# The rebuilt tower, its patches loaded on ScalarE's queue: residuals turned raw, roots in diagonals

## The chip, the cores and the metric

One Trainium2 chip; the program runs on all eight of its cores, each with two of the sixteen images. The metric is the device time in microseconds (us) of the slowest core, from launch to end. Each core has TensorE (PE: matmuls; PEld is its weight load), VectorE (DVE), ScalarE (ACT), GpSimd (POOL) and SyncE (SP, which here only issues DMA transfers). The engines run their own instruction lists and meet through semaphores. SBUF is the on-chip memory of 128 partitions, PSUM the eight banks that TensorE writes.

## What is computed

All in fp32, for 16 images of 3x96x96, in patches of 16x16: 36 tokens of 768 numbers.

```python
h = patches @ W.T + b + pos                             # 768 -> 256
# block 0: linear attention, 16 heads of 16
q, k = relu(q) + 1e-6, relu(k) + 1e-6                   # q, k, v = layernorm(h) @ qkv_w.T + qkv_b
h += (q . cumsum(k v) / q . cumsum(k)) @ out_w.T + out_b
# block 1: quantised feed-forward part
xq = round(127 x / max|x|) ; wq = clip(round(w / mean|w|), -1, 1)
h += bit_linear(silu(depthwise_conv3(bit_linear(layernorm(h), w1))), w2)   # 256 -> 1024 -> 256
# block 2: causal attention, rotated q and k, relative positions
s  = q . k + q . rel[k - q] ; p = softmax(causal(s / 4))
h += (p . v + p . rel[k - q]) @ w_o.T
# block 3: feed-forward part with eight LoRA experts, two of them picked for each token
x = layernorm(h)
h += x @ base_w.T + base_b + 2 * sum_e gate_e * (x @ A_e @ B_e)
```

## The kernel before

A core has NI=2 images of L=36 tokens, so TOK=72 rows; where an image must start at a partition of its own they stand at 0 and 64 (SLOT), in ROWS=100 rows. The 256 features D are KD=2 columns of P=128. There are no loops over tiles: the program is one pass through the four blocks, written out by hand as one list for each engine, with a semaphore for each hand-over. So the order of the work is the order in which each engine's list is written, and there is nothing that could reorder it.

- **Loads.** `load` (L234) issues the transfers on SyncE's queue one after the other: `x_in` (patches), four parts of the embedding weights `tokw` (`TOKW_PARTS`), positions, constants by partition (`cols`) and by row (`rows`), the projections of block 0 (`qk0`, `v0`), the quantised weights `w1` in two halves, `o0`, `w2` (1 MB in one transfer), then the weights of blocks 2 and 3.
- **Fillers.** `keep_clock(b, n)` (L304) puts n matmuls of zeros, 128x512 in bf16, on TensorE. The constants `WARM_...` set how many stand at each wait.
- **Block 0.** Embedding matmuls (L324), an addition of positions on VectorE, layernorm, turn to columns (`columns`, transposes), projections (`feature_product`, L285); the scores (L360) use queries copied by ScalarE into two half-masked forms (`q0_eo`), and behind them stand the values product (L370), the division, the turn to columns (L377) and the output projection (L385).
- **Quantised weights.** ScalarE sums absolute values (`absolute`, L559); `weight_sum` (L315) adds over partitions on TensorE; VectorE makes the scale; GpSimd multiplies and rounds (L688, by adding and so dropping the low bits); VectorE and, for three eighths of `w1`, GpSimd (L692) clip; ScalarE subtracts the rounding constant and writes bf16 (`unbias`, L553). In `weight_sum(6, (2,))` TensorE waits for the sum over all of `w2` ahead of the output projection of block 0.
- **Block 1.** First product in two halves of four columns (L410), the three taps of the convolution as ScalarE, GpSimd and VectorE passes in SBUF, silu, rounding, second product (L427).
- **Block 2.** Rotated queries and keys, distance scores q . rel (L443), which go to DRAM (`qr_stored`) and come back skewed (`rel_in`); the scores themselves (L452) go the same way (`zs_in`), to serve for the sum over distances. VectorE adds, masks and subtracts the greatest, ScalarE takes exponentials (`ph`, `zh`), TensorE turns them (`turn`, L471) and weighs the values (L491).
- **Block 3.** Layernorm, then router, LoRA and base products, two biases through matmuls with a row of ones, the gate, output.
- **Roots.** Each layernorm takes its root on ScalarE (L536), whose tables of functions (Sqrt, Silu, Exp) are loaded in between (L548).

## Time and profile before

| | us |
|---|---|
| median of the two runs | 73.59 (72.95 to 74.23) |
| profiled execution, its own time | 72.95 |
| span of that execution, slowest core (core 5) | 71.2 |
| spans of all eight cores | 68.8 to 71.2 |
| TensorE matmul busy | 58.8 (83%) |
| VectorE busy | 35.6 (50%) |
| ScalarE busy | 29.8 (42%) |
| GpSimd busy | 18.3 (26%) |

The time has 1.75 us outside of the span. TensorE's busy time holds 30.0 us of fillers. The parts of the profile read below are the chain of waits (what the last instruction was waiting for, followed back), the timeline of single instructions, and a table by stretch, whose borders are the ends of steps that everything later needs.

### The profile page before, as it was taken

How to read it: one execution, taken by the hardware profiler on the slowest of the kernel's cores; microseconds unless marked ns; L12 is line 12 of the kernel's file. 1: busy time of each engine (PE TensorE's matmuls, PEld its weight loads, DVE VectorE, ACT ScalarE, POOL GpSimd, SP SyncE). 2: the span in 40 equal slices, each digit the busy share in tenths (PEclk: the TensorE clock that was granted, in tenths of full speed). 3: DMA queues.
4: the chain of work that ended last, by engine and by line, in shares of the span. 5: the costliest groups of instructions: out<-in, count | busy, mean ns of one | idle time of the engine just before them, and what ended most of it. 6: DMA issues, size and time to landing. Idle time of an engine off the chain costs nothing.

```text
span 71.2 us, 1132 instructions; the slowest of 8 cores (68.8 to 71.2 us)
## 1 busy us (share of the span) xinstructions
PE 58.8 (83%) x406; PEld 31.6 (44%) x406; DVE 35.6 (50%) x124; ACT 29.8 (42%) x62; POOL 18.3 (26%) x32
## 2 busy tenths in 40 slices
PE   5987999958699999999876969949908999979930
PEld 2321533943562744463233628537303575528520
DVE  0000255422373738969997544922249994352620
ACT  5200002089283147959888020276200679063110
...
GB/s 0 246 120 253 314 249 168 222 417 441 387 308 337 86 50 52 11 5 0 0 0 0 9 0 0 0 36 153 154 107 0 0 0 9 0 0 0 0 0 41
DMA packets 3379, 7.43 MB, mean 104 GB/s; under 512 B 365, under 2 KB 1405, under 8 KB 3246
## 3 DMA queue, kind: packets, MB, share of 16 engines
...
HBM read 6.51 MB, written 0.86 MB: 103 GB/s over the span
## 4 chain that ended last, share of the span: by engine, by line
PE 32%; DMA 20%; DVE 17%; ACT 14%; SPq 7%; issue 6%; DVEq 0%
DMA w_sb<-in_w 12%; PE psum L304 10%; SPq L234 6%; DMA distance_scores<-qr_sb 4%; DMA rel<-distance_scores 4%; ACT L548 4%; PE psum L471 3%; PE psum L385 3%; DVE stats L726 2%; PE psum L370 2%; PE psum L443 2%; DVE sc L915 2%; ACT tap_here L600 2%; PE psum L505 2%; PE psum L315 1%
## 5 line engine op out<-in xcount | busy, mean ns | idle before, releaser
L304 PE MATMUL psum<-const-float32-0.0 128*128 128x512 bf16 x105 | 30.0, 428 | 2.9 <-DVE sc L915 2.1
L304 PEld LDWEIGHTS psum<-const-float32-0.0 128*128 128x128 bf16 x105 | 10.5, 107 | 15.4 <-issue 5.0
L548 ACT ACT_TABLE_LOAD x6 | 7.7, 1283 | 1.5 <-PEq L1053 0.7
L536 ACT ACTIVATE std<-mv,eps_col 72x1 f32<-72x1 f32 x4 | 1.2, 297 | 14.3 <-DVE mv L727 14.3
L688 POOL TENSOR_SCALAR w_sb<-w_sb,winv 128x2048 f32<-128x2048 f32 x2 | 3.9, 1968 | 8.7 <-DVE winv L764 8.6
L324 PE MATMUL psum<-tokw_sb,x_sb 128*72 128x256 f32 x12 | 4.0, 477 | 1.0 <-DMA tokw_sb<-in_tok_w 1.0
L712 POOL TENSOR_TENSOR qt<-qr_sb,top 100x288 f32<-100x288 f32 x2 | 1.8, 896 | 10.5 <-DVE top L920 10.5
L741 DVE TENSOR_TENSOR pos_bias<-pos_sb 72x256 f32<-72x256 f32 x1 | 0.4, 422 | 7.6 <-DMA pos_sb<-in_pos 7.6
L698 POOL TENSOR_SCALAR tap_before<-g,cols_sb 128x72 f32<-128x72 f32 x6 | 2.7, 466 | 4.0 <-DVE g L828 4.0
L692 POOL TENSOR_SCALAR w_sb<-w_sb 128x768 f32<-128x768 f32 x1 | 3.5, 3457 | 0.1
L324 PEld LDWEIGHTS psum<-tokw_sb,x_sb 128*72 128x72 f32 x12 | 1.8, 171 | 3.6 <-DMA tokw_sb<-in_tok_w 1.8
L553 ACT ACTIVATE w1t<-w_sb 128x1024 bf16<-128x1024 f32 x2 | 2.1, 1050 | 2.7 <-DVE w_sb L791 2.7
L638 ACT ACTIVATE ph<-sc 100x288 f32<-100x288 f32 x2 | 0.9, 444 | 5.4 <-DVE sc L924 5.4
L559 ACT ACTIVATE w1t<-w_sb 128x1024 bf16<-128x1024 f32 x2 | 2.1, 1060 | 2.1 <-DMA w_sb<-in_w 2.1
L704 POOL COPY x<-xf 128x216 f32<-128x216 f32 x2 | 0.7, 366 | 8.9 <-ACT xf L541 8.9
L770 DVE TENSOR_TENSOR st<-psum,cols_sb 100x288 f32<-100x288 f32 x2 | 0.9, 458 | 3.5 <-PE psum L360 3.5
L559 ACT ACTIVATE w2t<-w_sb 128x2048 bf16<-128x2048 f32 x1 | 1.9, 1911 | 1.6 <-DMA w_sb<-in_w 1.6
L600 ACT ACTIVATE tap_here<-g,cols_sb 128x72 f32<-128x72 f32 x8 | 2.2, 344 | 0.8 <-DVE g L828 0.8
L460 PE MATMUL psum<-qkv_sb,x 128*108 128x256 f32 x8 | 1.9, 386 | 0.7 <-ACT s_sb L621 0.7
L915 DVE TENSOR_TENSOR sc<-s_sb,rel 100x288 f32<-100x288 f32 x2 | 1.1, 652 | 2.2 <-DMA rel<-distance_scores 2.2
L553 ACT ACTIVATE w2t<-w_sb 128x1280 bf16<-128x1280 f32 (+1 forms) x2 | 2.1, 1050 | 0.2 <-DVE w_sb L791 0.2
L791 DVE TENSOR_SCALAR w_sb<-w_sb 128x1280 f32<-128x1280 f32 (+1 forms) x3 | 2.2, 731 | 0.0
...
## 6 DMA issues: line engine op xcount, KB each, us to landing
...
```

Source lines behind the costliest of these rows:

```text
L234: sp.dma_start(dst, src).then_inc(sem(name), 16)
L304: pe.matmul(bank(b), zero.to_broadcast([P, P]), zero.to_broadcast([P, 512]), start=True, stop=True, skip_group_check=True)
L324: last = pe.matmul(bank(0)[0:TOK, 0:D], x_sb[:, k, :], tokw_sb[:, k, :], start=(k == 0), stop=(k == KP - 1), skip_group_check=True)
L548: nc.scalar.activation(scratch[:, n:n + 1], eps_col[:, :], func)
L553: nc.scalar.activation(wt, w, ACT.Copy, bias=-ROUND).then_inc(sem(ready), 1)
L559: nc.scalar.activation(wt, w, ACT.Abs, accum_out=wabs[:, n:n + 1]).then_inc(sem("wabs_ready"), 1)
L600: nc.scalar.activation(tap_here[:, m, :].rearrange("p (i q) -> p i q", q=L), g[:, m, :, 1:L + 1], ACT.Copy, scale=cw[:, 3 * m + 1:3 * m + ...
L688: pool.tensor_scalar(w[:, :], w[:, :], winv[:, n:n + 1], ROUND, ALU.mult, ALU.add).then_inc(sem("wround_ready"), 1)
L692: pool.tensor_scalar(w1_part(W1_FIRST, MH), w1_part(W1_FIRST, MH), ROUND - 1.0, ROUND + 1.0, ALU.max, ALU.min).then_inc(sem("w1clip_ready" ...
L698: last = pool.tensor_scalar(tap_before[:, m, :].rearrange("p (i q) -> p i q", q=L), g[:, m, :, 0:L], cw[:, 3 * m:3 * m + 1], cb[:, m:m + 1 ...
L791: dve.tensor_scalar(w, w, ROUND - 1.0, ROUND + 1.0, ALU.max, ALU.min).then_inc(sem("wclip_ready"), 1)
L915: dve.tensor_tensor(sc[0:ROWS, heads].rearrange("p h k -> p k h"), s_sb[0:ROWS, :, heads], rel[0:ROWS, :, heads], ALU.add)\
```

## The change

- The load of the patches, the positions (36 rows in place of 72), a bias of the output projection (`o_bias`) and `rows` go to ScalarE's queue, ahead of its first table load. `w2` comes in two loads, `qk0` and `v0` come ahead of `w1`, the first part of `tokw` is one sixth in place of two.
- Positions are added on TensorE by a matmul with a 0/1 matrix `twice`, which GpSimd makes by two selections at the start; all embedding matmuls stand behind it.
- In each layernorm the rows are turned raw or only centred. The root comes in with the turn, as a diagonal (`unit0`), or as a broadcast beside it; the mean of block 2 is taken off by a further matmul.
- In block 0 the keys, not the queries, are split by VectorE, and the values product is written turned, so that `a0`'s transposes go. The denominators come from small matmuls with `pair_ones`.
- The sums of `w2` are taken behind the first product of block 1, not ahead of the output projection. GpSimd does all rounding and all clipping, in halves; `w1` stays in its codes and a matmul with `middle` (a constant) takes off the offset. Convolution taps go partly to TensorE, with diagonal matrices, into PSUM.
- In block 2 the rotation of the keys is a second projection with swapped weights (`k_swap`, made by GpSimd), the distance scores come from sixteen small matmuls, and 112 rows in place of 100 are stored. The scores are turned before the exponential, by matmuls with `slot_unit`; a second set with `slot_less` takes off the greatest, and ScalarE takes exponentials from PSUM.
- In block 3 the two bias matmuls, the root and two table loads on the path are gone; router, LoRA and base products start from the turned raw rows; GpSimd takes the root as a power.

```diff
--- before.py
+++ after.py
...
-TOKW_PARTS = [(0, 2), (2, 4), (4, 5), (5, 6)]
+TOKW_PARTS = [(0, 1), (1, 3), (3, 5), (5, 6)]
...
-            load("x_in", x_sb[:, :, :], x)
...
-                    load("pos_in", pos_sb[0:TOK, 0:2, :], pos[:, 0:2, :])
...
-            load("rows_in", rows_sb[:, :], rows)
...
+            load("v0_in", qkv0_sb[:, :, 2 * D:], qkv0_w[:, :, 2 * D:])
             load("w1a_in", w1_sb[:, 0:HID], w1[:, 0:HID])
-            load("v0_in", qkv0_sb[:, :, 2 * D:], qkv0_w[:, :, 2 * D:])
             load("w1b_in", w1_sb[:, HID:], w1[:, HID:])
...
-            load("w2_in", w2_sb[:, :], w2)
+            load("w2a_in", w2_sb[:, 0:HID], w2[:, 0:HID])
+            load("w2b_in", w2_sb[:, HID:], w2[:, HID:])
             load("qkv1_in", qkv1_sb[:, :, :], qkv1_w)
+            load("ffn1_in", ffn1_sb[:, :, :], ffn1_w)
...
+            sp.dma_start(scratch_rows(y_dram, 0, ZROW, STORED, L * H), qr_sb[0:STORED].rearrange("p r h -> p (r h)")).then_inc(sem("qr_stored"), 16)
...
+            sp.wait_ge(sem("s_stored"), 16)
+            load_keys(sp, 0)
...
+            pe.wait_ge(sem("pos_in"), 32)
+            pe.wait_ge(sem("twice_ready"), 1)
+            pe.matmul(bank(0)[0:TOK, 0:D], twice[:, :, :].rearrange("p i q -> p (i q)"), pos_sb[:, :], start=True, stop=False,
+                      skip_group_check=True)
...
-            pe.wait_ge(sem("cols_in"), 16)
-            pe.wait_ge(sem("xn0_ready"), 1)
-            columns("xt0_full", 1, xn[0], TOK, TOK)
...
+            for c in range(KD):
+                last = pe.matmul(bank(1)[:, c * TOK:(c + 1) * TOK], centred[0][0:TOK, c * P:(c + 1) * P], unit0[0:TOK, :], start=True,
+                                 stop=True, skip_group_check=True)
...
+            denominators0(0)
+            values0(1).then_inc(sem("v0_full"), 1)
+            denominators0(1)
+            weight_sum(6, (0, 1))
...
+            for i in range(NI):
+                pe.wait_ge(sem(f"v2_{i}_ready"), 2)
...
-            keep_clock(7, WARM_TURN)
-            for c in range(KD):
-                pe.wait_ge(sem("a0_ready"), c + 1)
-                for i in range(NI):
-                    last = pe.transpose(bank(2 + 3 * c)[:, i * L:(i + 1) * L], a0[0:L, i, c * P:(c + 1) * P], ident[0:L, 0:L])
-                last.then_inc(sem("at0_full"), 1)
-                if c == 0:
-                    keep_clock(7, 2)
-            weight_sum(6, (2,))
...
+            pe.wait_ge(sem("centred1_ready"), 1)
+            columns("xt1_full", 6, centred[1], TOK, TOK)
...
+            pe.wait_ge(sem("qscale_ready"), 1)
+            broadcast("qb_full", 3, qscale[0:TOK, 0:1], ident)
...
+            weight_sum(0, (2, 3), W2_SUM)
...
+                pe.matmul(bank(0)[:, c * TOK:(c + 1) * TOK], res2[0:TOK, c * P:(c + 1) * P], ident[0:TOK, 0:TOK], start=(c == 0), stop=False,
...
+            projected1("q1_full", BANK_QK1[0], qkv1_sb, 0, xf[1])
...
+            projected1("k1_full", BANK_QK1[1], qkv1_sb, D, xf2_scaled)
...
+            projected1("ks1_full", 0, k_swap, 0, xf2_scaled)
...
+            turn_scores(0, 0)
+            keep_clock(0, WARM_TOP, added=True)
+            less_top(0, 0, False).then_inc(sem("pt_full"), 1)
+            turn_scores(2, 1)
+            less_top(4, 0, True)
+            less_top(2, 1, False).then_inc(sem("pt_full"), 1)
...
+            weigh_keys(0)
+            turn_distances(4, 0)
+            weigh_keys(1)
+            turn_distances(5, 1)
+            weigh_distances(0)
+            weigh_distances(1).then_inc(sem("pv1_full"), 1)
...
-            columns("xt3_full", 3, xn[3], TOK, TOK)
...
+            columns("xt3_full", 3, res3, TOK, TOK)
...
+            act.dma_start(x_sb[:, :, :], x).then_inc(sem("x_in"), 16)
+            act.dma_start(pos_sb[0:L, :], pos[0:L, 0, :]).then_inc(sem("pos_in"), 16)
...
-                act.wait_ge(sem("q0f_ready"), c + 1)
-                for n in range(2):
-                    nc.scalar.activation(q0_eo[:, c, n, :], q0_f[:, c, :], ACT.Copy, scale=parity[:, n:n + 1]).then_inc(sem("q0_ready"), 1)
-            absolute("w1b_in", w1t_flat[:, HID:], w1_sb[:, HID:], 1)
-            act.wait_ge(sem("v2_ones"), NI)
+            absolute("w1a_in", w1_abs[:, 0:HID], w1_sb[:, 0:HID], 0)
+            absolute("w1b_in", w1_abs[:, HID:], w1_sb[:, HID:], 1)
...
+            absolute("w2b_in", w2t_flat[:, HID:], w2_sb[:, HID:], 3)
...
+                nc.scalar.activation(ptf[0:G3, c].rearrange("p n r -> p (n r)"), bank(2 * c)[0:G3, 0:3 * ROWS], ACT.Exp).then_inc(sem("pt_ready"), 1)
...
-            root(3)
-            table(ACT.Exp)
...
+            nc.scalar.activation(expo[0:TOK, :], logit[0:TOK, :], ACT.Exp, bias=less_best[0:TOK, :]).then_inc(sem("expo_ready"), 1)
...
-                pool.tensor_scalar(w[:, :], w[:, :], winv[:, n:n + 1], ROUND, ALU.mult, ALU.add).then_inc(sem("wround_ready"), 1)
...
-                    pool.tensor_scalar(w1_part(W1_FIRST, MH), w1_part(W1_FIRST, MH), ROUND - 1.0, ROUND + 1.0, ALU.max, ALU.min).then_inc(sem("w1clip_ready"), 1)
...
+                link(pool.tensor_scalar(w, w, winv[:, 0:1], CODE, ALU.mult, ALU.add))
+                pool.tensor_scalar(w, w, CODE + 1.0, CODE - 1.0, ALU.min, ALU.max).then_inc(sem("w1clip_ready"), 1)
...
+                link(pool.tensor_scalar(part, part, winv[:, 1:2], ROUND, ALU.mult, ALU.add))
+                pool.tensor_scalar(part, part, ROUND + 1.0, ROUND - 1.0, ALU.min, ALU.max).then_inc(sem("w2clip_ready"), 1)
...
+            pool.tensor_tensor(rstd[0:TOK, 3:4], std[0:TOK, 3:4], minus_half[0:TOK, :], ALU.pow).then_inc(sem("rstd3_ready"), 1)
...
-            dve.tensor_tensor(h0[0:TOK, :], bank(0)[0:TOK, 0:D], pos_bias[0:TOK, :], ALU.add).then_inc(sem("h0_ready"), 1)
...
+            moments(0, bank(0)[:, 0:D])
+            dve.tensor_scalar(centred[0][0:TOK, :], bank(0)[0:TOK, 0:D], mv[0:TOK, 0, 0:1], None, ALU.subtract).then_inc(sem("centred0_ready"), 1)
...
+                dve.tensor_tensor(of(sc, c).rearrange("p (j n) k -> p j n k", n=2), pair_scores(c),
...
+                dve.tensor_reduce(top[0:ROWS, heads], of(sc, c), AX.X, ALU.max).then_inc(sem("top_ready"), 1)
...
-                dve.tensor_tensor(sc[0:ROWS, heads], sc[0:ROWS, heads], top[0:ROWS, heads].unsqueeze(2).to_broadcast([ROWS, HC, L]),
...
```

TensorE in the second half of block 0, before (L315 weight sums, L370 values product, L304 fillers, L377 transposes of `a`, L385 output projection):

```order
L315 MATMUL psum<-wabs,ones 128x1 [waits wabs_ready,st_ready]
L315 MATMUL psum<-wabs,ones 128x1 [waits wabs_ready]
L370 MATMUL psum<-v,st 36x2x17 [waits st_ready,v2_ready]
L370 MATMUL psum<-v,st 36x2x17 x7
L370 MATMUL psum<-v,st 36x2x17 [waits st_ready]
L370 MATMUL psum<-v,st 36x2x17 x7
L304 MATMUL psum<-const-float32-0.0 128x512 x3
L377 MATMUL psum<-cols_sb,a 128x36 [waits a0_ready]
L377 MATMUL psum<-cols_sb,a 128x36
L304 MATMUL psum<-const-float32-0.0 128x512 x2
L377 MATMUL psum<-cols_sb,a 128x36 [waits a0_ready]
L377 MATMUL psum<-cols_sb,a 128x36
L315 MATMUL psum<-wabs,ones 128x1 [waits wabs_ready]
L385 MATMUL psum<-o_sb,af 72x256 [waits af0_ready,o0_in]
L385 MATMUL psum<-o_sb,af 72x256 [waits af0_ready]
```

The same place after (L437 denominators, L442 value projection, L382 weight sums, L461 values product, L370 filler, L469 output projection):

```order
L437 MATMUL psum<-st,pair_ones 32x72 [waits st_ready,pair_ones_ready]
L437 MATMUL psum<-st,pair_ones 32x72 x3
L442 MATMUL psum<-qkv_sb,xs 100x256
L437 MATMUL psum<-st,pair_ones 32x72 [waits st_ready]
L437 MATMUL psum<-st,pair_ones 32x72 x3
L382 MATMUL psum<-wabs,ones 128x1 [waits wabs_ready] x2
L370 MATMUL psum<-const-float32-0.0 128x512
L461 MATMUL psum<-st,v 32x36 [waits v2_0_ready]
L461 MATMUL psum<-st,v 32x36 x7
L461 MATMUL psum<-st,v 32x36 [waits v2_1_ready]
L461 MATMUL psum<-st,v 32x36 x7
L469 MATMUL psum<-o_sb,af 72x256 [waits af0_ready,o0_in]
L469 MATMUL psum<-o_sb,af 72x256 [waits af0_ready]
```

The wait for the third weight sum and the turn of `a` have left the place between values product and output projection.

TensorE in the softmax of block 2, before (L471 turns of exponentials, L491 weighing):

```order
L471 MATMUL psum<-cols_sb,ph 108x100 [waits ph_ready,v3_ready]
L471 MATMUL psum<-cols_sb,ph 108x100
L471 MATMUL psum<-cols_sb,ph 72x100
L471 MATMUL psum<-cols_sb,ph 108x100 [waits ph_ready]
L471 MATMUL psum<-cols_sb,ph 108x100
L471 MATMUL psum<-cols_sb,ph 72x100
L471 MATMUL psum<-cols_sb,zh 108x100 [waits zh_ready]
L471 MATMUL psum<-cols_sb,zh 108x100
L471 MATMUL psum<-cols_sb,zh 72x100
L471 MATMUL psum<-cols_sb,zh 108x100 [waits zh_ready]
L471 MATMUL psum<-cols_sb,zh 108x100
L471 MATMUL psum<-cols_sb,zh 72x100
L491 MATMUL psum<-v,ptf 36x48 [waits pt_ready]
L491 MATMUL psum<-v,ptf 36x48 x3
```

After (L622 turn of the scores, L628 the greatest of each row taken off, L370 fillers, L645 weighing of values, L636 turn of the distance part):

```order
L622 MATMUL psum<-slot_unit,sc 108x100 [waits ss_ready,v3_ready]
L622 MATMUL psum<-slot_unit,sc 108x100
L622 MATMUL psum<-slot_unit,sc 72x100
L370 MATMUL psum<-const-float32-0.0 128x512 x2
L628 MATMUL psum<-slot_less,top_wide 108x100 [waits wide_ready]
L628 MATMUL psum<-slot_less,top_wide 108x100
L628 MATMUL psum<-slot_less,top_wide 72x100
...
L628 MATMUL psum<-slot_less,top_wide 108x100 [waits wide_ready]
L628 MATMUL psum<-slot_less,top_wide 108x100
L628 MATMUL psum<-slot_less,top_wide 72x100
L645 MATMUL psum<-v,ptf 64x51 [waits pt_ready,constant_made]
```

What was one transpose is two matmuls, and the exponential now stands between these and the weighing.

GpSimd from the weights on, before (L688 multiplies and rounds, L692 clips, L698 convolution taps):

```order
L688 TENSOR_SCALAR w_sb<-w_sb,winv 128x2048
L692 TENSOR_SCALAR w_sb<-w_sb 128x2x384
L688 TENSOR_SCALAR w_sb<-w_sb,winv 128x2048
L698 TENSOR_SCALAR tap_before<-g,cols_sb 128x72 x6
```

After (L906 and L917 multiply and round, L907 and L918 clip, L912 and L913 make `k_swap`):

```order
L906 TENSOR_SCALAR w_sb<-w_sb,winv 128x2x512
L907 TENSOR_SCALAR w_sb<-w_sb 128x2x512
L906 TENSOR_SCALAR w_sb<-w_sb,winv 128x2x512
L907 TENSOR_SCALAR w_sb<-w_sb 128x2x512
L912 COPY k_swap<-qkv_sb 128x128
L913 COPY k_swap<-qkv_sb 128x128
L912 COPY k_swap<-qkv_sb 128x128
L913 COPY k_swap<-qkv_sb 128x128
L917 TENSOR_SCALAR w_sb<-w_sb,winv 128x1024
L918 TENSOR_SCALAR w_sb<-w_sb 128x1024
L917 TENSOR_SCALAR w_sb<-w_sb,winv 128x1024
L918 TENSOR_SCALAR w_sb<-w_sb 128x1024
```

The clip of a part has become a clip of everything, and the taps have left.

## Rows read from the trace of the kernel before

**Rows 1.** The page, chain that ended last, shares of the span by engine.

```profile
PE 32%; DMA 20%; DVE 17%; ACT 14%; SPq 7%; issue 6%; DVEq 0%
```

**Rows 2.** Eleven stretches of core 5: length, engines busy, granted clock, DMA share, GB/s.

```profile
0.00:9.31 9.31, 7.57 (x21) 2.87 (x21) 0.48 (x2) 1.49 (x2) 4.20 (x16) 1.00 0.74 194
9.31:12.53 3.22, 3.14 (x14) 1.20 (x15) 2.08 (x7) 0.58 (x2) 1.55 (x3) 1.00 0.94 191
12.53:25.93 13.40, 11.82 (x107) 7.37 (x108) 5.52 (x21) 6.90 (x13) 6.00 (x3) 0.79 0.80 294
25.93:30.71 4.78, 4.62 (x33) 2.34 (x32) 3.94 (x13) 3.27 (x6) 1.39 (x1) 0.87 0.08 32
30.71:39.92 9.21, 7.84 (x46) 3.69 (x43) 7.44 (x23) 7.04 (x16) 2.70 (x6) 1.00 0.01 3
39.92:43.00 3.08, 2.52 (x13) 0.92 (x11) 1.65 (x5) 0.58 (x2) 0.09 (x1) 1.00 0.00 0
43.00:46.78 3.78, 3.32 (x36) 2.58 (x36) 2.99 (x22) 0.80 (x2) 0.58 (x2) 1.00 0.00 0
46.78:52.46 5.68, 4.11 (x48) 2.31 (x35) 0.85 (x2) 2.61 (x4) 0.00 (x0) 1.00 0.39 115
52.46:59.36 6.90, 5.66 (x68) 3.42 (x69) 6.51 (x13) 3.09 (x7) 1.75 (x2) 0.75 0.06 21
59.36:69.08 9.72, 8.20 (x48) 4.89 (x47) 4.11 (x16) 3.45 (x9) 0.00 (x0) 1.00 0.01 2
69.08:71.20 2.12, 0.00 (x0) 0.00 (x0) 0.00 (x0) 0.00 (x0) 0.00 (x0) 1.00 0.11 35
```

**Rows 3.** Core 5, SyncE: issues of the first weight loads (start, us).

```profile
1.20 1.35 SPq L234 DMA_DIRECT2D tokw_sb<-in_tok_w  x3
```

**Rows 4.** Core 5, TensorE: projections of block 1, output projection, transposes.

```profile
12.53 1.98 PE L285 MATMUL psum<-xs,qkv_sb 128*128 128x72 f32 x16
...
23.95 1.96 PE L385 MATMUL psum<-o_sb,af 128*72 128x256 f32 x4
...
57.25 1.03 PE L471 MATMUL psum<-cols_sb,zh 100*108 100x100 f32 x6
```

**Rows 5.** Core 5, ScalarE: sum of absolute weights, copy of the values.

```profile
14.48 1.06 ACT L559 ACTIVATE w1t<-w_sb 128x1024 bf16<-128x1024 f32 x1 [2.09 <-DMA w_sb<-in_w]
...
17.60 0.74 ACT L579 COPY v<-psum 36x256 f32<-36x256 f32 x2
```

**Rows 6.** Core 5, GpSimd: constants, then rounding and clipping of weights.

```profile
9.50 0.29 POOL L680 CAST ident_bf<-cols_sb 128x128 bf16<-128x128 f32 x1 [4.60 <-DMA cols_sb<-in_cols]
9.84 0.69 POOL L681 TENSOR_TENSOR rel_block<-cols_sb 128x288 f32<-128x288 f32 x1
...
19.74 1.97 POOL L688 TENSOR_SCALAR w_sb<-w_sb,winv 128x2048 f32<-128x2048 f32 x1 [8.64 <-DVE winv L764]
21.80 3.46 POOL L692 TENSOR_SCALAR w_sb<-w_sb 128x768 f32<-128x768 f32 x1
```

**Rows 7.** Core 0, ScalarE: the sum of the second weights.

```profile
20.15 1.91 ACT L559 ACTIVATE w2t<-w_sb 128x2048 bf16<-128x2048 f32 x1 [2.10 <-DMA w_sb<-in_w]
```

**Rows 8.** Core 0, TensorE: the output projection behind it.

```profile
22.45 1.06 PE L385 MATMUL psum<-o_sb,af 128*72 128x256 f32 x4
```

**Rows 9.** Core 0, GpSimd: clipping, and rounding of the second weights.

```profile
21.51 2.77 POOL L692 TENSOR_SCALAR w_sb<-w_sb 128x768 f32<-128x768 f32 x1
24.37 1.97 POOL L688 TENSOR_SCALAR w_sb<-w_sb,winv 128x2048 f32<-128x2048 f32 x1
```

**Rows 10.** Core 0, VectorE: clip beside that clip, centring beside that rounding.

```profile
22.16 0.85 DVE L791 TENSOR_SCALAR w_sb<-w_sb 128x1280 f32<-128x1280 f32 x1
...
24.75 1.73 DVE L803 TENSOR_SCALAR xn<-res,mv 72x256 f32<-72x256 f32 x1
```

**Rows 11.** Core 5, VectorE: the same centring.

```profile
27.15 0.35 DVE L803 TENSOR_SCALAR xn<-res,mv 72x256 f32<-72x256 f32 x1
```

**Rows 12.** The page, costliest groups: loads of ScalarE tables.

```profile
L548 ACT ACT_TABLE_LOAD x6 | 7.7, 1283 | 1.5 <-PEq L1053 0.7
```

**Rows 13.** Core 5, chain of waits: the store of the distance scores.

```profile
46.78 2.71 DMA distance_scores<-qr_sb
```

1040 lines of the change are left out of this document (607 added, 433 removed).

## The prediction

> **What bounds the kernel now.** I read the chain of waits first: no engine holds it, TensorE has a third, transfers a fifth, VectorE and ScalarE the rest [rows 1]. So it is a chain of hand-overs, and I went by stage. Eleven stretches between points that everything later needs (end of the embedding, start of the first projection, end of the first output projection, end of the first half product of block 1, end of the second product, first query product, issue of the store, landing of the distance scores, weighed values, last matmul, end) sum to the span [rows 2]. The 13.40 us stretch up to the output projection is the longest, and the one with the most DMA behind the start. The timelines say why. On ScalarE the sum over each half of w1 takes 1.06 us and starts with the landing of its half, the first at 14.48 after a wait of 2.09; the copies of the values stand behind the second, at 17.60 [rows 5]. TensorE then waits for the sum over all of w2, 1.91 us [rows 7]. On core 5 the product behind it runs at half clock, 1.96 us against 1.06 on core 0 [rows 4, 8]; that stretch was granted 0.79 [rows 2].
>
> **How I sum.** Each stretch of core 5 is re-costed for the new lists, then the whole is closed with what lies outside of the span: 72.95 less 71.2 is 1.75 us. The median of the runs, 73.59, is 1.009 of the profiled 72.95, and the sum is raised by that.
>
> **Start to embedding, 9.31 to 8.6.** SyncE issued its loads 0.45 us apart (three in 1.35) [rows 3]. Two of six issues ahead of the last weight part go to ScalarE's queue, which at that time has nothing but a table load. That is the whole of the move in the title, and it can give at most 2 x 0.45 = 0.9. 1024 KB in place of 1128 KB must land; at the stretch's 194 GB/s [rows 2] that is 0.5. The two are not independent: a queue that is full gains nothing by an earlier issue. The ends are 0 and 1.4; I take 0.7, the middle. The addition of positions leaves VectorE and is one matmul, ahead of the weights' landing.
>
> **To the first projection, 3.22 to 2.5.** The addition, one normalising pass and one wait for the turned rows go; the root joins as a diagonal. A VectorE pass over 72x256 takes 0.35 us [rows 11], so two of them are 0.7.
>
> **To the output projection, 13.40 to 8.5.** This is the largest term. The second half of w1 now lands at about 14.48, less the 0.9 of issue and less 104 KB, plus 256 KB of value weights and its own 512 KB at the stretch's 294 GB/s [rows 2, 5]: 14.45 - 0.9 - 0.4 + 0.9 + 1.75 = 15.8. Then its sum, 1.06 and 0.19 to read it out; three of the value copies, 0.37 each [rows 5]; values product, about 0.4 at the small products' 0.12 a record [rows 4]; the division and copy 0.5; and half of the 1.06 pair [rows 8]. End at 19.6. What went is the wait for w2's sum (its 1.91 now lies beside block 1), the turn of `a`, and the lost clock: fewer waits of over 1 us stand between. If the clock is lost here all the same, 0.9 comes back.
>
> **To the first half product, 4.78 to 3.7**: one centring pass, 0.35 [rows 11], and the wait for a copy in bf16 go, and the turn stands beside the search for the greatest. It needs the codes of the first half of w1: the scale is ready 0.45 behind w1's sums, at 17.5, and rounding and clipping of 1024 elements at GpSimd's rounding price, 1.97 for 2048 [rows 6], end the halves at 19.5 and 21.5, ahead of their use at 22 and 23.3. **To the second product, 9.21 to 9.2.** Taps fewer in SBUF against matmuls and ScalarE passes for them; and w2's codes. GpSimd makes `k_swap` behind w1 (four copies like the 0.29 [rows 6], 1.2), then w2 from about 25.4, when the sums behind the first product and the scale are there; four passes of 1.0 end at 29.4, ScalarE's subtraction at 30.5, use at 31.2. So it hides by 0.7 us.
>
> **The clip is the disputed price.** The one GpSimd clip of the trace took 2.77 us for 768 elements on core 0 and 3.46 on core 5 [rows 6, 9], while rounding, one instruction of the same kind over the same buffer, took 1.97 for 2048. By the rounding a 1024 clip is 1.0, by the clips 3.7 or 4.6; now also the order is min then max, before it was max then min, and no row has that. I take 1.0: the clip has no fixed price on the same work, so something beside it is in the 2.77, and VectorE's clip of the other weights ran inside it [rows 9, 10], which has left. Break-even is 1.3 us a clip.
>
> **To the query product, 3.08 to 2.3**: one VectorE pass and ScalarE's root leave the path to the turn, two broadcasts come in. **To the store, 3.78 to 5.1**: the swapped key projection, 4 products of 0.25 (1.98 for eight [rows 4]), 1.0; sixteen small products for the distance scores against two, of which half is beside the key rotation, +0.6; four ScalarE copies for two, +0.5; less VectorE's rotation, -0.8. **Round trip, 5.68 to 5.4**: the store's 2.71 [rows 13] and the reading behind it stay; 112 rows for 100 is 12% more of bytes that are only part of either, and the issue is earlier in line.
>
> **Softmax, 6.90 to 8.3.** Twelve transposes of 0.17 (1.03 for six) go, 2.0; 24 matmuls of two records each come, 0.24 each by the same 0.12 a record [rows 4], 5.8. Of the 3.8 more, ten stand beside the search for the greatest or beside the exponentials, 2.4. So +1.4. **Block 3, 9.72 to 7.9**: a table load of 1.28 [rows 12], two bias matmuls and a normalising pass of 0.35 leave the path, and rows are turned raw while moments are taken. **Tail 2.12 to 2.1.**
>
> Sum: 8.6 + 2.5 + 8.5 + 3.7 + 9.2 + 2.3 + 5.1 + 5.4 + 8.3 + 7.9 + 2.1 = 63.6; with 1.75, 65.35; times 1.009, **65.9 us**.
>
> **VectorE beside GpSimd.** On core 0 a VectorE pass from SBUF to SBUF took 1.73 us when it began inside GpSimd's rounding [rows 9, 10]. GpSimd now works without a pause from 17.5 to 29.4, over all of VectorE's part of block 1. Four or five such small passes could pay 0.2 to 0.5 each on the path: 0 to +2.0. Most of them now read PSUM; I take 0 and keep 2.0 for the range. The Trainium skill, "SBUF — State Buffer", on who interferes with whom, tells of an exclusive lock between these two engines for such passes; the 1.73 agrees with it.
>
> **Rivals.**
> 1. *The clip stays slow.* For: the only rows of a GpSimd clip. Against: a price that differs by a quarter between cores. At 3.7 each GpSimd goes without a pause, 17.5 + 4.7 x 2 + 1.2 + 4.7 x 2 = 37.5, the subtraction ends at 38.6 and the product at 40.0 in place of 32.5: +7.5, 73.5, no change. At 4.6 it is 3.6 more: 77.1, and that is the way to a kernel slower than before. It decides from 4.1 a clip on (75.1). Chance 0.12, a third of it above 75.1.
> 2. *TensorE at 1.2 GHz in block 2.* The softmax stretch was granted 0.75 before [rows 2]. Ten us of products at half speed, of which a quarter to a half is on the path, +2.7 to +5.5: 68.6 to 71.4. For: more waits on ScalarE between. Against: more real work on TensorE. Chance 0.09.
> 3. *The selections at the start are late.* All embedding matmuls stand behind `twice`. GpSimd was busy for 4.20 us in the first stretch [rows 2]; if the selections cost as much more than a memset, `twice` comes at about 6.5, and six products of 0.53 (1.06 for two [rows 8]) and the rest of the chain end at 10.2, +1.6: 67.5. Against: a copy and a product of another kind, 9.50 + 0.29 and 9.84, follow each other with no gap [rows 6]. The Trainium skill, "GPSIMD Engine Reference", on instruction dispatch, gives about 6 us for the first call of a freshly loaded kernel, which would make it +2.6, an estimate by that page; the trace does not show such a call. Chance 0.04.
> 4. *The patches' move does nothing*: 66.6, inside the forecast.
> 5. *More is hidden than I grant*: turns wholly beside VectorE, -1.6, embedding at its lower end, -0.7, clock kept, -0.8: under 62.8. Chance 0.09.
>
> **How the numbers follow.** The forecast has 0.66, with 62.8 to 68.3 of its own: the three gains of rival 5 below, and above the port's 2.0 and 0.4 for the larger store. Range 62.0 to 70.3: it leaves out the slow clip (0.12), half of rival 2 and half of rival 5. A measurement can tell about 2%, that is 72.1 and 75.1. Slower than 75.1: 0.04 from rival 1 and 0.03 for a stage I sized at half its cost. Within: 0.08. Faster: the rest, 0.85.
>
> **What would show it.** Embedding end at 8.6 with core 5's loads issued from two queues; the output projection at 19.6 with full clock; GpSimd's clips near 1.0 us and its last before 30; TensorE not waiting for w2's codes; 24 matmuls of 0.24 in the softmax, and a stretch there of 8.3, the one that grows with the store's. Wrong would be a gap of TensorE ahead of the second product of block 1, or VectorE passes of over 1 us beside GpSimd.

## The result, and the profile after

The changed kernel takes 70.85 us, median of 14 executions (69.39 to 73.74), against 74.34 us of 12 of the kernel before. The ratio of these medians is 0.953. In most executions some cores ran at a lower clock than the others and the time was longer; the ratio of the fast executions alone, only 2 of the 14 of the changed kernel, is 0.9625, with a 95% interval of 0.9535 to 0.9716. The verdict on record is "unclear"; that the kernel is faster is read from this interval, the medians and the cores below together. It is slower than the range of the prediction, 62.0 to 70.3, allowed; 65.9 was expected.

Each execution also gives the span and the mean granted clock of every core. This is the profiled one, 69.39 us:

```profile
core 0: 65.4 us, clock 1.000
core 1: 66.4 us, clock 1.000
core 2: 65.1 us, clock 1.000
core 3: 66.4 us, clock 1.000
core 4: 66.6 us, clock 1.000
core 5: 66.1 us, clock 1.000
core 6: 67.6 us, clock 0.975
core 7: 67.7 us, clock 0.975
```

Six cores keep their clock and span 65.1 to 66.6; the two that show 0.975 end last. Over all 14 executions 42 of the 112 cores show a clock below 0.985. The median span of cores that kept it is 65.9, the median of the slowest core in each execution 69.1, and 1.77 lie outside of the span. For the kernel before, in the 7 executions beside the first set of experiments, 45 of 56 cores are low, cores that keep their clock span 69.2, the slowest 73.4. So the change gives 3.3 us on a core that keeps its clock, and a further 1.0 by fewer low cores; the forecast of 63.6 for the span was 2.3 short of the one and 5.5 of what counts.

The stretches of core 0 of the changed kernel, with the borders of [rows 2] (embedding, first projection, output projection, first half product, second product, query product, store, landing of the distance scores, weighed values, last matmul, end), columns as there:

```profile
0.00:10.23 10.23, 9.38 (x31) 3.90 (x31) 0.09 (x2) 1.49 (x2) 8.43 (x34) 1.00 0.81 203
10.23:13.30 3.07, 3.07 (x15) 1.52 (x15) 1.71 (x8) 0.57 (x2) 1.76 (x6) 1.00 0.91 157
13.30:20.76 7.46, 6.87 (x111) 5.08 (x110) 4.55 (x18) 4.24 (x9) 4.98 (x14) 1.00 1.01 347
20.76:24.91 4.15, 3.85 (x29) 2.00 (x27) 2.96 (x11) 2.81 (x6) 4.06 (x7) 1.00 0.73 247
24.91:34.48 9.57, 8.65 (x61) 5.69 (x58) 7.04 (x25) 7.42 (x16) 4.37 (x5) 1.00 0.08 31
34.48:36.83 2.35, 1.82 (x11) 1.18 (x10) 1.72 (x5) 0.57 (x2) 0.00 (x0) 1.00 0.00 0
36.83:41.50 4.67, 4.67 (x62) 4.23 (x61) 2.64 (x11) 0.81 (x5) 1.17 (x3) 1.00 0.00 0
41.50:47.00 5.50, 4.81 (x51) 2.56 (x49) 1.34 (x5) 2.46 (x6) 0.00 (x0) 1.00 0.42 127
47.00:55.32 8.32, 7.52 (x87) 6.88 (x88) 3.26 (x6) 2.49 (x6) 0.00 (x0) 1.00 0.07 21
55.32:62.83 7.51, 6.78 (x38) 3.84 (x36) 3.82 (x16) 1.11 (x5) 1.45 (x3) 1.00 0.01 2
62.83:65.40 2.57, 0.00 (x0) 0.00 (x0) 0.50 (x2) 0.00 (x0) 0.00 (x0) 1.00 0.11 29
```

Predicted were 8.6, 2.5, 8.5, 3.7, 9.2, 2.3, 5.1, 5.4, 8.3, 7.9 and 2.1. The four stretches of block 2 came within 0.5 us each; the largest term, the third stretch, is 1.0 below its forecast, and not by the path that I had summed (see below). The head did not come: 10.23, longer than the 9.31 of before. It is TensorE's row on core 7, with start, duration, and the wait ahead in brackets, that tells why:

```profile
0.85 4.05 PE L370 MATMUL psum<-const-float32-0.0 128*128 128x512 bf16 x12 [0.85 <-PEq L1293]
6.62 0.65 PE L389 MATMUL psum<-pos_sb,twice 37*72 37x256 f32 x2 [1.73 <-DMA pos_sb<-in_pos]
7.20 0.65 PE L397 MATMUL psum<-tokw_sb,x_sb 128*72 128x256 f32 x2
7.69 0.82 PE L370 MATMUL psum<-const-float32-0.0 128*128 128x512 bf16 x3
8.35 1.02 PE L397 MATMUL psum<-tokw_sb,x_sb 128*72 128x256 f32 x4
9.21 0.38 PE L370 MATMUL psum<-const-float32-0.0 128*128 128x512 bf16 x1
9.42 1.46 PE L397 MATMUL psum<-tokw_sb,x_sb 128*72 128x256 f32 x6
```

TensorE had nothing to do for 1.73 us, until the positions had landed, and from there to 10.88 it has not one wait. The group of embedding products is held at its head, and what follows, seven products and four fillers, is then TensorE's own length. The weights, which I had as the bound, are there in time. On core 0 the positions came at 5.97, on core 4 at 7.28. They stand behind the patches on ScalarE's queue; the patches themselves took 4.6 us to land on this core and 3.1 to 3.7 on the other seven (2.8 to 3.3 before). `twice`, which the rival had late, was ready in time:

```profile
1.56 0.26 POOL L850 TENSOR_SCALAR_AFFINE_SELECT twice<-twice 37x72 f32<-37x72 f32 x1
...
21.36 1.04 POOL L907 TENSOR_SCALAR w_sb<-w_sb 128x1024 f32<-128x1024 f32 x1
...
31.81 1.04 POOL L918 TENSOR_SCALAR w_sb<-w_sb 128x1024 f32<-128x1024 f32 x1
```

The same rows show the disputed clip: 1.04 us for 1024 elements, and the last ends at 32.85, before the second product's start at 35.37 on that core.

The third stretch holds no wait for weights. ScalarE's sum over the second half of `w1` begins right behind that over the first, and TensorE takes its result up at 17.89, in its own order, without a wait; core 0:

```profile
16.22 1.06 ACT L736 ACTIVATE w_abs<-w_sb 128x1024 bf16<-128x1024 f32 x1
17.89 0.61 PE L382 MATMUL psum<-wabs,ones 128*128 128x1 f32 x4
```

On all eight cores the output projection starts 6.41 us behind the first projection, whether that starts at 13.07 or at 14.61, while the second sum starts anywhere from 14.85 to 16.31. No landing sets this stretch; TensorE's own row and VectorE's copies and divisions do. By the chain of waits of the slowest core the kernel is now TensorE's, two thirds of the span where before it was a third [rows 1]:

```profile
PE 64%; DMA 15%; DVE 10%; issue 3%; ACTq 2%; ACT 2%; DVEq 1%; SPq 0%
```

### The profile page after: what moved, and what is told of

Same layout as the page of the kernel before. It is cut to its first block, busy times and chain, and to the rows that moved or that the text cites. A ratio compares the mean times of both kernels' runs of the same rounds, so it can differ in the third digit from the quotient of the medians.

```text
span 67.7 us, 1316 instructions; the slowest of 8 cores (65.1 to 67.7 us)
## 1 busy us (share of the span) xinstructions
PE 57.6 (85%) x482; PEld 37.3 (55%) x482; DVE 29.5 (44%) x107; ACT 23.7 (35%) x56; POOL 26.1 (39%) x68
## 4 chain that ended last, share of the span: by engine, by line
PE 64%; DMA 15%; DVE 10%; issue 3%; ACTq 2%; ACT 2%; DVEq 1%; SPq 0%
PE psum L370 15%; DMA pos_sb<-in_pos 7%; PE psum L351 7%; PE psum L397 4%; DMA rel<-distance_scores 4%; DMA distance_scores<-qr_sb 4%; PE psum L628 3%; PE psum L469 3%; PE psum L693 2%; PE psum L636 2%; PE psum L622 2%; PE psum L442 2%; PE psum L653 2%; PE psum L511 2%; DVE rden L997 2%
## 5 line engine op out<-in xcount | busy, mean ns | idle before, releaser
L370 PE MATMUL psum<-const-float32-0.0 128*128 128x512 bf16 x71 | 21.0, 419 | 0.8 <-PEq L1293 0.8
L370 PEld LDWEIGHTS psum<-const-float32-0.0 128*128 128x128 bf16 x71 | 7.5, 112 | 9.2 <-issue 4.8
L917 POOL TENSOR_SCALAR w_sb<-w_sb,winv 128x1024 f32<-128x1024 f32 x2 | 2.2, 1119 | 2.8 <-DVE winv L980 2.7
L906 POOL TENSOR_SCALAR w_sb<-w_sb,winv 128x1024 f32<-128x1024 f32 x2 | 2.2, 1117 | 2.3 <-DVE winv L980 2.3
L622 PE MATMUL psum<-slot_unit,sc 100*108 100x100 f32 (+1 forms) x12 | 1.5, 259 | 1.5 <-DVE sc L1160 1.5
L1160 DVE TENSOR_TENSOR sc<-psum,rel 100x288 f32<-100x288 f32 x2 | 1.3, 630 | 3.2 <-DMA rel<-distance_scores 3.2
L628 PE MATMUL psum<-slot_less,top_wide 100*108 100x100 f32 (+1 forms) x24 | 2.5, 255 | 0.0
L628 PEld LDWEIGHTS psum<-slot_less,top_wide 100*108 100x108 f32 (+1 forms) x24 | 2.4, 164 | 0.2 <-ACT top_wide L817 0.2
L770 ACT ACTIVATE psum<-g,cols_sb 128x72 f32<-128x72 f32 x6 | 2.2, 399 | 0.4 <-PE psum L506 0.4
L622 PEld LDWEIGHTS psum<-slot_unit,sc 100*108 100x108 f32 (+1 forms) x12 | 1.2, 164 | 2.0 <-issue 2.0
L469 PE MATMUL psum<-o_sb,af 128*72 128x256 f32 x4 | 1.8, 598 | 0.6 <-DVE af L1002 0.6
L736 ACT ACTIVATE w_abs<-w_sb 128x1024 bf16<-128x1024 f32 x2 | 2.1, 1058 | 0.2 <-DMA w_sb<-in_w 0.2
```

What stands on the lines that cost most here:

```text
L370: pe.matmul(bank(b), zero.to_broadcast([P, P]), zero.to_broadcast([P, 512]), start=not added, stop=True, skip_group_check=True)
L469: last = pe.matmul(bank(0)[0:TOK, 0:D], af[0][:, k, :], o0_sb[:, k, :], start=False, stop=(k == KD - 1), skip_group_check=True)
L622: pe.matmul(out, row_of(sc, c, a, z), slot_unit[0:ROWS, 0:ROWS], start=(a == 0), stop=False, skip_group_check=True)
L628: last = pe.matmul(out, row_of(top_wide, c, a, z), slot_less[0:ROWS, 0:ROWS], start=(first and a == 0), stop=not first, skip_group_check=True)
L736: nc.scalar.activation(wt, w, ACT.Abs, accum_out=wabs[:, n:n + 1]).then_inc(sem("wabs_ready"), 1)
L770: nc.scalar.activation(conv(m).rearrange("p (i q) -> p i q", q=L), g[:, m, :, 1:L + 1], ACT.Identity, scale=cw[:, 3 * m + 1:3 * m + 2], bi ...
```

## Experiments

All ratios are to the kernel before on the same chip in the same set. One called "of medians" takes all executions and compares with the 0.953 above; one with an interval compares with 0.9625. "Low cores" are those with a mean clock below 0.985, counted over all executions of a kernel. Where the text gives ends of the embedding, they are of the eight cores of its profiled execution.

### The head

**Patches back on SyncE.**

```diff
...
+            load("x_in", x_sb[:, :, :], x)
...
-            act.dma_start(x_sb[:, :, :], x).then_inc(sem("x_in"), 16)
```

> The changed kernel with the load of the patches alone back at the head of SyncE's queue; positions, o_bias and rows stay on ScalarE's queue, where positions are now first. Theory (all embedding products stand behind the positions, which landed at 5.7 to 7.3 us because they are issued behind the patches at 1.26): positions are issued 0.4 earlier, the matmul of the positions starts at about 5.3 to 6, and the patches land no later than that, so the embedding ends 0.3 to 1.0 earlier than the 10.9 of core 7 and 10.2 of core 0, ratio 0.95 to 0.96. Rival (the move of the patches is what it was meant to be, two issues less on SyncE): the four parts of the weights come 0.4 later each, the embedding ends 0.4 later, ratio 0.968.

69.86 us against 75.19, ratio of medians 0.929; cores with full clock 65.4, 0.5 less than 65.9 (from another set of runs, but the changed kernel had 65.9 in two). The patches landed somewhat sooner from the head of SyncE's queue, 2.8 to 3.3 us over the eight cores, median 3.0, than from ScalarE's, 3.1 to 4.6, median 3.5. On the slowest core of each (KB, and us from issue to landing; first the changed kernel, then this one):

```profile
x_sb<-in_x ACTq DMA_DIRECT2D x1, 216.0 KB, 4.6
```

```profile
x_sb<-in_x SPq DMA_DIRECT2D x1, 216.0 KB, 3.3
```

The positions' matmul starts at 4.9 to 6.1 in place of 5.7 to 7.3, the embedding ends at 9.7 to 10.6. The rival is out. On five of the eight cores the product now starts at 6.05 to 6.06, right behind the twelve fillers at the start of the program, so there the fillers hold it and no longer the landing.

**The title's edit by itself**, in the kernel before:

```diff
...
-            load("x_in", x_sb[:, :, :], x)
...
+            act.dma_start(x_sb[:, :, :], x).then_inc(sem("x_in"), 16)
```

> The kernel before with only the load of the patches on ScalarE's queue: the move of the title by itself. Theory (two queues share the same transfers' bandwidth, the patches land later than alone): the patches land at 5 or later in place of about 4.3, the weights 0.4 earlier, the embedding ends within 0.4 of where it did, ratio 0.995 to 1.005. Rival (issue was the limit): 0.45 earlier on every core, ratio 0.99 to 0.995.

74.97 against 75.34, five executions. The patches took 3.5 to 5.3 us to land, median 4.6, in place of 2.8 to 3.3; the first product started at 4.3 to 6.1 us (before 4.3 to 5.0), the embedding ended at 8.1 to 11.5 (before 8.7 to 10.6). No gain can be told.

**Positions last.**

```diff
...
-            pe.wait_ge(sem("pos_in"), 32)
-            pe.wait_ge(sem("twice_ready"), 1)
-            pe.matmul(bank(0)[0:TOK, 0:D], twice[:, :, :].rearrange("p i q -> p (i q)"), pos_sb[:, :], start=True, stop=False,
-                      skip_group_check=True)
...
-                last = pe.matmul(bank(0)[0:TOK, 0:D], x_sb[:, k, :], tokw_sb[:, k, :], start=False, stop=(k == KP - 1),
+                last = pe.matmul(bank(0)[0:TOK, 0:D], x_sb[:, k, :], tokw_sb[:, k, :], start=(k == 0), stop=False,
...
+            pe.wait_ge(sem("pos_in"), 32)
+            pe.wait_ge(sem("twice_ready"), 1)
+            last = pe.matmul(bank(0)[0:TOK, 0:D], twice[:, :, :].rearrange("p i q -> p (i q)"), pos_sb[:, :], start=False, stop=True,
+                      skip_group_check=True)
```

> The changed kernel with the matmul of the positions as the last of the embedding group in place of the first. Theory (the positions' landing holds the whole group): the first weight product starts when patches and first part are there, at about 5.4, seven products and four fillers then end at 9.8 to 10.0, 0.3 to 1.2 us earlier than with the wait; ratio near 0.953. Rival (weights set the end, the waits before the last part are covered by the positions): the end stays at 10.2 to 11.5, ratio 0.9625, and idle time appears ahead of later weight parts.

70.21 against 75.19, ratio of medians 0.934; full-clock cores 65.2; the group ends with the positions at 9.6 to 10.4. So the wait was worth 0.7, somewhat less than the theory's best.

**No fillers between the parts.**

```diff
...
-WARM_PART = {1: 3, 3: 1, 5: 0}
+WARM_PART = {1: 0, 3: 0, 5: 0}
```

> The changed kernel without the four fillers between the parts of the embedding weights. Theory (behind the positions TensorE is the bound, it has no idle time until the end of the embedding): the four fillers, 1.03 us on core 7 from 7.69 to 8.35 and 9.21 to 9.42 by their starts, give 0.9 back, embedding end 10.0 on a core that had 10.9, ratio 0.95. Rival (the parts land as late as the fillers end): idle time takes their place and nothing is gained, ratio 0.9625. A second rival: the clock falls where they were, over 1 us worse.

69.33 against 75.19, ratio of medians 0.922; full-clock cores 64.8, 1.1 less. TensorE on core 0:

```profile
6.06 0.65 PE L389 MATMUL psum<-pos_sb,twice 37*72 37x256 f32 x2
6.64 2.81 PE L397 MATMUL psum<-tokw_sb,x_sb 128*72 128x256 f32 x12
```

Twelve records without a gap in 2.81 us: with nothing between them, TensorE is the bound from the positions on, and the fillers had been on the path.

**Head edits together**: `e6_head` is these three edits; `e10_head_second` puts the positions second in place of last.

> The three edits of the head together: patches at the head of SyncE's queue, the positions' matmul last of its group, no fillers between the parts. Theory (positions, then TensorE, bound the head; behind both the weights' landing does): the parts land at about 8.2 to 8.6, the embedding ends at 9.0 to 9.3, 1.5 us earlier than unedited, and everything behind moves with it: full-clock cores 64.4, ratio 0.02 below unedited. Rival (the next stage waits for qk0 or the weights of block 1, which do not come earlier): the embedding ends earlier, but the projection starts no earlier than 12.6, and less than 0.7 is left.

69.85 against 74.61, 0.9535 (0.936 to 0.971); full-clock cores 65.4. The three gains do not add: the positions' product of 0.58 stands at the end, and the second or third part of the weights is waited for by 0.5 to 1.1. The projection started 0.7 earlier than in the unedited kernel, not 1.5.

> The changed kernel with the patches at the head of SyncE's queue, the positions' matmul as the second of its group, where TensorE waited 0.5 to 1.1 us for the second part of the weights, and no fillers between parts. Theory: embedding ends at 9.1 to 9.4, full-clock cores 64.6 to 64.9, ratio 0.015 below the changed kernel's own 0.9625. Rival (the positions land behind the second part, as on cores 4 and 7 of the changed kernel): end near 9.8, no better than the three edits with the positions last.

69.88 against 75.34, full-clock cores 65.3, 23 of 72 low; the end is 9.6 to 11.5, and the theory fails. It could not do what I said of it: as written, the positions' product stands behind the wait for the second part, which ends at 6.7 to 7.6, and never lies in it. The last run below mends that.

### The sum of w2

```diff
...
+            weight_sum(0, (2, 3), W2_SUM)
...
-            weight_sum(0, (2, 3), W2_SUM)
...
+            absolute("w2b_in", w2t_flat[:, HID:], w2_sb[:, HID:], 3)
...
-            absolute("w2b_in", w2t_flat[:, HID:], w2_sb[:, HID:], 3)
```

> The changed kernel with the sum over w2 taken again ahead of the output projection of block 0 (both halves, ScalarE's second sum right behind its first). Theory (the prediction's: the sum of w2 was on the path of block 0 and its move off it is part of the gain): ScalarE ends the second half's sum at 21.5 or later, by the landing, the output projection starts at about 22 in place of 20.3, +1.5 to +2 us. Rival (w2 lands early enough and ScalarE is free): +0.3 or less.

72.11 against 74.61, 0.991 (0.980 to 1.002). TensorE on core 3:

```profile
20.72 0.38 PE L382 MATMUL psum<-wabs,ones 128*128 128x1 f32 x2 [0.71 <-ACT w2t L736]
22.45 0.43 PE L382 MATMUL psum<-wabs,ones 128*128 128x1 f32 x2 [1.35 <-ACT w2t L736]
22.75 1.96 PE L470 MATMUL psum<-o_sb,af 128*72 128x256 f32 x4
```

The output projection starts at 20.9 to 22.8 in place of 19.5 to 21.0, and 7.8 to 8.8 us behind the first projection in place of 6.41, as expected. What I had not weighed is the other half: behind waits of 0.71 and 1.35 us it runs at 1.2 GHz, 1.96 us, and 42 of 48 cores are low. The move of this sum, a wait of 1.4 us or more, also bought the clock there. In the time it doesn't show: the unedited kernel of the same set took 73.04 by its median, with falls of its own.

### The clip

```diff
...
-                pool.tensor_scalar(w, w, CODE + 1.0, CODE - 1.0, ALU.min, ALU.max).then_inc(sem("w1clip_ready"), 1)
+                pool.tensor_scalar(w, w, CODE - 1.0, CODE + 1.0, ALU.max, ALU.min).then_inc(sem("w1clip_ready"), 1)
...
-                pool.tensor_scalar(part, part, ROUND + 1.0, ROUND - 1.0, ALU.min, ALU.max).then_inc(sem("w2clip_ready"), 1)
+                pool.tensor_scalar(part, part, ROUND - 1.0, ROUND + 1.0, ALU.max, ALU.min).then_inc(sem("w2clip_ready"), 1)
```

> The changed kernel with the operands of GpSimd's four clips in the order of the kernel before, greatest first and then least, in place of least and then greatest. Theory (the order of the two operations sets the price of the clip): each clip of 1024 takes 3.7 us or more in place of 1.04, the codes of w2 come about 8 to 10 us later, ratio 1.05 to 1.10. Rival (the 2.77 us before were contention with VectorE's clip): each stays near 1.0 to 1.5, ratio 0.96 to 0.97.

81.97 against 75.19, ratio of medians 1.09; all 32 cores are low. Nothing else is edited. GpSimd on core 0:

```profile
18.99 1.12 POOL L906 TENSOR_SCALAR w_sb<-w_sb,winv 128x1024 f32<-128x1024 f32 x1 [2.25 <-DVE winv L980]
20.20 3.64 POOL L907 TENSOR_SCALAR w_sb<-w_sb 128x1024 f32<-128x1024 f32 x1
...
31.87 3.62 POOL L918 TENSOR_SCALAR w_sb<-w_sb 128x1024 f32<-128x1024 f32 x1
```

3.64 us for what takes 1.04 the other way round, and so on all eight cores (3.62 to 3.64 against 1.04). TensorE waits 4.07 us for the codes of w1 ahead of the second half of its first product, and the second product of block 1 ends at 43.2 in place of 34.5. In the kernel before, with its one clip turned to least and then greatest:

> The kernel before with only the order of GpSimd's one clip changed, least first and then greatest. Theory (order sets the price, 1.04 us for 1024 elements): the clip of 768 takes about 0.8 in place of 2.77; it is off the path, since the first product of block 1 waits for the rounded activations, so the time changes by less than 0.5%, ratio 0.995 to 1. Rival (only a contiguous clip is quick): it stays at 2.7.

```profile
20.58 0.83 POOL L692 TENSOR_SCALAR w_sb<-w_sb 128x768 f32<-128x768 f32 x1
```

0.83 on all eight cores against 2.77 on seven [rows 9]; the time is 74.23 against 75.34, five executions, in which a gain of half a per cent can't be told. Quick, strided or not. The 2.77 was the order, not VectorE beside it, which I had argued; the price I took was right and its reason wrong. Why core 5 had 3.46 [rows 6] stays open.

### The clock

`e0_changed_again` is the changed kernel beside those of its set.

> The changed kernel without any edit, beside the others of this set, so that they have it on the same chip. All theories: 0.95 to 0.965 of the kernel before; cores that keep their clock 65.9 us of span, some three or four cores in eight with a stretch at half clock, each such stretch 1.5 to 2 us.

73.04 against 74.61 (six executions, 68.49 to 74.04), full-clock cores 65.9 again, 21 of 48 low, and the slowest core of an execution at 71.35, where the first set had 69.1: so far the median of the same kernel moves with the falls, at the same span of the cores that keep their clock.

Nearly all falls of the clock had one of three places in the profiled executions. One is the head, shown further below. At the output projection of block 0, behind a gap of 0.58 us in TensorE's row, here core 7 and core 0 of the changed kernel:

```profile
20.36 1.77 PE L469 MATMUL psum<-o_sb,af 128*72 128x256 f32 x4 [0.58 <-DVE af L1002]
```

```profile
19.71 1.05 PE L469 MATMUL psum<-o_sb,af 128*72 128x256 f32 x4 [0.59 <-DVE af L1002]
```

and, dearer, in block 2. Core 2 and core 1 of `e10_head_second`:

```profile
34.77 0.67 PE L546 MATMUL psum<-cols_sb,res 72*128 72x72 f32 x4 [0.44 <-DVE res L1099]
...
37.40 1.89 PE L352 MATMUL psum<-xf_scaled,qkv_sb 128*128 128x72 f32 x8
39.09 1.92 PE L352 MATMUL psum<-xf_scaled,k_swap 128*128 128x72 f32 x8
```

```profile
34.71 0.67 PE L546 MATMUL psum<-cols_sb,res 72*128 72x72 f32 x4 [0.44 <-DVE res L1099]
...
37.34 1.06 PE L352 MATMUL psum<-xf_scaled,qkv_sb 128*128 128x72 f32 x8
```

Both cores wait 0.44 for the residual at the same place; one then goes through the projections at half clock (1.89 for 1.06) and weighs its values at 58.1, the other at 55.1. The gaps look alike on cores that fall and on cores that don't, so a look can't decide it. I filled them.

**First gap**: one line behind the values product; `e11_head_second_gap` is the same on the edited head.

```diff
...
+            keep_clock(0, 2, added=True)
```

> The changed kernel with two fillers (0.43 us) in TensorE's gap of 0.58 us between the values product of block 0 and the output projection, where the clock of cores 6 and 7 fell. Theory A (that gap is what the fall follows): hardly a core falls there any more, fewer than one in four has any low stretch, full-clock cores stay at 65.9, the slowest core comes 1 to 2 us lower, ratio 0.01 to 0.025 below the unedited one. Theory B (the fall follows the long row of small products from 14 to 19 us, not the gap): as many cores fall, ratio as unedited.

71.07 against 74.61, 0.976 (0.965 to 0.987), 20 of 56 low.

> The same with two fillers in the gap ahead of the output projection. Theory A (the gap lets the clock fall): no core falls at the output projection, fewer low cores in all than without the fillers, slowest core 0.5 to 1 us lower. Theory B: as many low cores, same time.

70.07 against 75.34, 19 of 64 low. In the two profiled executions none of 16 cores falls at the output projection, without the fillers 11 of 56 did in seven, and a twelfth was low there already. But about as many cores are low in all: they fall elsewhere, and by themselves these fillers bring nothing that shows. It is also the test of whether any two fillers more would do.

**Both gaps** (on the edited head, the second edit alone shown), and that head again without them:

```diff
             last.then_inc(sem("f2_full"), 1)
-            keep_clock(4, 1)
+            keep_clock(4, 3)
```

> The head of the set before (patches on SyncE, positions second, no fillers between parts) with two fillers in the gap ahead of the output projection of block 0 and two more in the gap of 0.44 us behind the second product of block 1. Theory A (short gaps ahead of small products let the clock fall): no fall at the output projection, hardly one in block 2, low cores fewer than one in six, slowest core 66 to 67, ratio 0.92 to 0.93. Theory B (falls do not follow these gaps): about one core in three has a low stretch as before, slowest core 68.2, ratio 0.935 to 0.95.

> The same head without fillers in either gap, beside it on the same chip. Both theories: about one core in three low, slowest core 68.2, some falls at the output projection (12 of 56 profiled cores without the filler so far).

67.30 us (67.15 to 67.62) against 74.27, ratio **0.9092** (0.9056 to 0.9127), and none of 48 cores low. Beside it the same kernel without the four fillers: 70.22, 0.9463 (0.9412 to 0.9515), 26 of 64 low. Of the profiled execution the longest and the shortest span:

```profile
core 1: 65.4 us, clock 1.000
core 4: 64.7 us, clock 0.997
```

The fillers themselves cost nothing, the next product starts where it did:

```profile
33.92 0.81 PE L371 MATMUL psum<-const-float32-0.0 128*128 128x512 bf16 x3
34.73 0.67 PE L547 MATMUL psum<-cols_sb,res 72*128 72x72 f32 x4
```

**Which gap, and is it the head too?**

> The edited head with fillers in the second gap only. Theory (each gap guards its own stretch): falls at the output projection stay, one or two cores in eight at 2 us each, none in block 2, slowest core 67 to 67.5, ratio 0.925 to 0.935. Rival (the second gap is all that counts): 67.3, ratio 0.91.

67.59 against 74.56, 0.927 (0.918 to 0.937), 3 of 48 low, all at 0.974 in one execution. The second gap is most of it; no core shows 0.95 or less, which was the mark of a fall in block 2. The theory had more falls at the output projection, whose gap is open here and lies ahead of the filled one. 3 of 48 cores near 0.975 against 19 of 136 in the two runs of this head without fillers is too few to say whether they got rarer, and nothing here would explain it. So what the first gap's fillers add to the second's is not shown.

> The changed kernel with the four fillers in the two gaps and no other edit. Theory (the falls are most of the miss of the median, the head the rest): fewer than one core in ten low, slowest core 66.5, time 68.3, ratio 0.92. Rival (in the runs with the edited head it was the head that kept the clock): low cores one in three, time 70 to 71, ratio 0.95.

70.13 (68.17 to 71.59) against 74.56, 0.937 (0.922 to 0.952), 8 of 48 low. Between the two theories: of falls in block 2 one may be left (one core in 48 is at 0.942), but cores on which the positions land late still fall at the head, two of eight in the profiled execution, as two did in `e5_gap_fill` and one in `e0_changed_again`. Core 1:

```profile
7.08 0.90 PE L389 MATMUL psum<-pos_sb,twice 37*72 37x256 f32 x2 [1.97 <-DMA pos_sb<-in_pos]
7.92 1.13 PE L397 MATMUL psum<-tokw_sb,x_sb 128*72 128x256 f32 x2
8.84 1.49 PE L370 MATMUL psum<-const-float32-0.0 128*128 128x512 bf16 x3
```

After 1.97 us without work it runs the products of the embedding at half clock. The late positions thus cost twice. Not each time: core 7 of the changed kernel waited 1.73 and kept its clock.

**The positions' product in the wait.** The kernel with both gaps filled, and the product moved ahead of the wait for the second part:

```diff
+                if k == 1:
+                    pe.wait_ge(sem("pos_in"), 32)
...
                 if k in [a for a, z in TOKW_PARTS]:
```

> The best kernel so far (patches on SyncE, no fillers between parts, both gaps filled) with the positions' product ahead of the wait for the second part of the weights, not behind it. Theory (the positions land at 5.0 to 6.1 and the second part at 6.7 or later, so the product of 0.58 lies in the wait): embedding ends at 9.1 to 9.3 in place of 9.5 to 9.8, full-clock cores 64.7, 66.9 us, ratio 0.904. Rival (the positions land last): nothing changes, 67.3, ratio 0.909.

67.40 (67.18 to 68.22) against 74.87, ratio 0.908 (0.900 to 0.916), none of 48 low, full-clock cores 65.1 as before. The embedding ends at 9.2 to 10.1, on six cores sooner, by up to 0.6, but the first projection starts at 12.4 to 13.3 against 12.6 to 13.0, and nothing of it arrives at the end. The trace says why. VectorE's small pass that makes the diagonal, `unit`, takes 0.25 us, but now it mostly begins inside a product of GpSimd, and ends with it; core 1:

```profile
10.43 0.67 POOL L884 TENSOR_TENSOR rel_block<-cols_sb 128x288 f32<-128x288 f32 x1
10.49 0.67 DVE L964 TENSOR_SCALAR unit<-cols_sb,rstd 72x72 f32<-72x72 f32 x1
```

It takes 0.60 to 0.67 on four cores, and from the end of the embedding to the first projection there are 3.42 to 3.49 us in place of 3.07: as much more as the pass is longer. This is the hold-up of VectorE beside GpSimd that the prediction kept at 0, in a place where I had not looked for it. So the two kernels with the edited head and both gaps filled are the best, at 0.908 and 0.909 of the kernel before where the changed one is at 0.9625 (of medians 0.900 and 0.906 against 0.953).

## Why the prediction missed

- **Start to embedding**, forecast 8.6, measured 10.0 to 11.5. This step failed. I wrote that the positions' matmul lay "ahead of the weights' landing" and gave it nothing, and took two issues less on SyncE for a gain of 0.7. The rows showed the opposite: the positions landed last, at 5.7 to 7.3, behind patches that took 3.1 to 4.6 us on the second queue in place of 2.8 to 3.3; and I did not count the products and four fillers behind. That is 1.6 us on core 0 and 2.3 on the median core. My rival on `twice` had the right structure, all products behind one wait, and the wrong thing that was waited for.
- **To the first projection**, 2.5 against 3.07. Two VectorE passes went, but the pass that reads the embedding from PSUM takes 0.48, not 0.35, and the diagonal and its product came in: 0.6.
- **To the output projection**, 8.5 against 7.46. That w2's sum left the path is shown by the run that puts it back (1.4 us or more, and the clock). The path that I summed instead was not the one: I took the landing of w1's second half at 15.8, its sum and the copies, a bound that is fixed in time from the start of the program, but the stretch has 6.41 + 1.05 us wherever it starts. The end came at 20.76 and not at 19.6, since the head was late; and I had 0.5 for division and copy, where the division alone takes 1.07. That the term looks good is luck.
- **Block 1**, 3.7 and 9.2 against 4.15 and 9.57: 0.8 too short. **The clip**: 1.0 was right, for a reason that the runs refute. The rival with the slow clip had the mechanism and a low time: at 3.7 a clip, nearly the 3.64 measured, it gave 73.5 where 82.0 was measured. The second product ended at 43.2 and not at 40.0, and the clock fell as well, on all cores, which it did not price.
- **Block 2 and 3**: 2.3, 5.1, 5.4, 8.3, 7.9 against 2.35, 4.67, 5.50, 8.32, 7.51. The softmax, priced by records of 0.12 us, came out as summed. **Tail** 2.57 against 2.1.
- So a core that keeps its clock comes to 65.4 (core 0) to 65.9 (median) against 63.6, mostly by the head; on core 0 the misses of the other terms nearly cancel.
- **From one core to the time.** This failed most. I scaled by 1.009 from profiled to median and took the clock to be kept, with 0.09 for a fall in block 2, worked out at 68.6 to 71.4. A fall befalls about one core in three, and the time is that of the slowest of eight, so each of the 14 executions had at least one: 69.1 against 65.9. The time measured lies in the range of that rival, but not by its mechanism: it had the softmax of block 2 at half clock, and the falls begin at the output projection of block 0 (both of the profiled execution), at the head, or at the projections of block 2.
- **VectorE beside GpSimd**, kept at 0 with 2.0 for the range: in block 1 of the changed kernel no pass takes over 0.6 us, and I see none that is held. Where the embedding ends sooner, the pass for `unit` is, by up to 0.4 us, as shown above.
